# A lag of two tiles instead of three between ScalarE and VectorE, and GpSimd's sum ahead of its halving, in a CIN tower

### What does this kernel compute?

```
e   = stack of 32 gathered embeddings                 # (512, 32 fields, 32)
x1  = relu(einsum over (h, m): e[b,h,d] e[b,m,d] filter_0[h*32+m, n])      # (512, 128, 32)
x2  = relu(einsum over (h, m): e[b,h,d] x1[b,m,d] filter_1[h*128+m, n])    # (512, 128, 32)
z   = concat(x1, x2).sum(-1)                          # (512, 256)
h   = relu(concat(z, dense_ctx) @ W_top1 + b_top1)    # 272 -> 512
h   = relu(h @ W_top2 + b_top2)                       # 512 -> 256
y   = h @ W_top3
```

### Which lines change?

VectorE (and TensorE's banks for it) handles tile t − 2 instead of t − 3 while ScalarE handles tile t. In GpSimd's loop the sum of the preceding tile is written ahead of the halving of the tile's own.

```diff
-    LAG = 3
+    LAG = 2
...
-                    halve(DC * c + q)
                     if c + q > 0:
                         sum_up(DC * c + q - 1)
+                    halve(DC * c + q)
```

### Where does the old version spend its time?

The page is one execution under the profiler, slowest core; times in us unless marked ns, Lnnn a source line. Parts: engine busy times, 40 slices in busy tenths (PEclk is TensorE's granted clock), DMA queues, the critical chain, the costliest instruction groups (busy, mean ns, idle before and its releaser), DMA issues.

```text
span 888.5 us, 14442 instructions
## 1 busy us (share of the span) xinstructions
PE 835.9 (94%) x3605; PEld 670.4 (75%) x3605; DVE 760.4 (86%) x2392; ACT 766.1 (86%) x2582; POOL 667.5 (75%) x631
## 2 busy tenths in 40 slices
PE   0388999999999999999999999999999999999997
PEld 0156888878887888878887888878888888888773
DVE  0057999999999999989999999988999999999774
ACT  0458999999999999999999999999999999999862
POOL 6786888887797888888888888866676666667580
PEclk9999999999999999999999999999999999999999
DMA  9157667667666676668665776758666676765420
GB/s 268 27 131 198 139 163 170 155 152 172 158 158 142 159 174 158 156 146 186 153 163 132 171 169 156 162 134 186 150 149 156 161 163 150 163 144 105 90 54 0
DMA packets 56721, 131.51 MB, mean 148 GB/s; under 512 B 8684, under 2 KB 22028, under 8 KB 56541
## 3 DMA queue, kind: packets, MB, share of 16 engines
q0 software_dynamic: 22384, 68.70, 42.8%
q1 hardware_dynamic: 31324, 58.14, 19.7%
q10 hardware_dynamic: 2928, 3.76, 1.4%
HBM read 60.94 MB, written 5.15 MB: 74 GB/s over the span
## 4 chain that ended last, share of the span: by engine, by line
PE 82%; ACT 4%; POOL 4%; DMA 3%; DVE 3%; issue 2%; SPq 0%; DVEq 0%; POOLq 0%; ACTq 0%
PE ya L761 14%; PE ya L763 13%; PE ya L762 13%; PE yd L761 10%; PE yd L763 10%; PE yd L762 10%; ACT scaled L492 3%; POOL emb L315 3%; PE acc L761 3%; PE acc L763 3%; PE acc L762 3%; DVE acc L666 2%; DMA x<-xt_scratch 1%; DMA xb<-xt_scratch 1%; PE yd L895 1%
## 5 line engine op out<-in xcount | busy, mean ns | idle before, releaser
L492 ACT ACTIVATE scaled<-ya,emb 128x128 f32<-128x128 f32 x2312 | 663.6, 386 | 54.5 <-PE ya L763 48.3
L666 DVE SCALAR_TENSOR_TENSOR acc<-yd,emb,acc 128x128 f32<-128x128 f32 x1400 | 394.5, 341 | 7.2 <-PE yd L763 7.2
L338 POOL TENSOR_TENSOR quarter<-scaled 128x512 f32<-128x512 f32 x127 | 197.4, 1554 | 65.4 <-DMA scaled<-scaled 43.3
L761 PE MATMUL ya<-w_hi,prev_hi 128*128 128x512 f32 x578 | 228.1, 395 | 8.1 <-ACT scaled L492 6.3
L762 PE MATMUL ya<-w_lo,prev_hi 128*128 128x512 f32 x578 | 225.2, 390 | 0.0
L763 PE MATMUL ya<-w_hi,prev_lo 128*128 128x512 f32 x578 | 225.1, 390 | 0.0
L331 POOL DMA_DIRECT2D scaled<-scaled x127 | 119.9, 944 | 90.0 <-ACT scaled L492 80.6
L761 PE MATMUL yd<-w_hi,prev_hi 128*128 128x512 f32 x446 | 174.7, 392 | 0.6 <-DVE pooled_b L691 0.6
L763 PE MATMUL yd<-w_hi,prev_lo 128*128 128x512 f32 x446 | 173.6, 389 | 0.0
L762 PE MATMUL yd<-w_lo,prev_hi 128*128 128x512 f32 x446 | 173.6, 389 | 0.0
L315 POOL DMA_INDIRECT emb<-in_tbl,idx x128 | 137.0, 1070 | 28.6 <-issue 17.4
(11 more groups left out here) (103 smaller groups left out, 726.0 us busy)
## 6 DMA issues: line engine op xcount, KB each, us to landing
scaled<-scaled POOLq DMA_DIRECT2D x127, 512.0 KB, 6.8
xb<-xt_scratch SPq DMA_DIRECT2D x62, 512.0 KB, 5.8
x<-xt_scratch SPq DMA_DIRECT2D x62, 192.0 KB
xm<-xt_scratch SPq DMA_DIRECT2D x30, 256.0 KB, 2.9
emb<-in_tbl,idx POOLq DMA_INDIRECT x128, 4.0
scaled<-in_L_rec_filter SPq DMA_DIRECT2D x8, 256.0 KB, 7.2
xt_scratch<-xt_stage SPq DMA_DIRECT2D x7, 256.0 KB, 3.0
w_second_index_twice<-in_L_rec_filter ACTq DMA_DIRECT2D x2, 512.0 KB, 6.0
```

Source lines behind the costliest of these rows:

```text
L338: pool.tensor_tensor(four, piece[:, 0:C], piece[:, C:2 * C], ALU.add).then_inc(quartered, 1)
L492: op = act.activation(scaled[:, tile % PR, C * j + N * i:C * j + N * (i + 1)], ya[:, n % RA, N * i:N * (i + 1)], ACT.Copy, scale=scale_of( ...
L666: dve.scalar_tensor_tensor(after, y_part, scale_of(tile, HB * j + i), before, ALU.mult, ALU.add).then_inc(chained, 1)
L761: pe.matmul(dst, v_hi, m_hi, start=start, stop=False)
```

### What were the times without the change?

| | us |
|---|---|
| profiled execution | 890.34 |
| its span | 888.5 |
| TensorE busy | 835.9 (94%) |
| ScalarE busy | 766.1 (86%) |
| VectorE busy | 760.4 (86%) |
| GpSimd busy | 667.5 (75%) |
| TensorE busy in 110 to 840 | 726.8 of 730 |

### Did it help?

Run time went up by 34.2%.

The changed kernel took 1192.72 us (median of ten, 1185.69 to 1201.58) against 889.29 us, a ratio of 1.3417 with a 95% interval of 1.3371 to 1.3463. The profiled execution took 1201.1 us with a span of 1199.3.

What follows compares the result with a forecast made beforehand. GpSimd was taken to set the pace at 9.2 us per tile: 64.2 until the first halving, 1159 for 126 cycles, 35.0 behind the last, 1.8 between span and time, 1260 us; 1150 to 1360 in 8 cases of 10.

Steps and rivals of the forecast that it cites:

- GpSimd's landing and sum come into series and set the pace: In GpSimd's loop: landing plus sum with nothing overlapping, a cycle of about 9.2 us against TensorE's 6.26.
- VectorE's tile waits for its sum, and TensorE fills its three PSUM banks and waits too: In VectorE and TensorE: both wait, so GpSimd sets the pace at about 9.2 us per tile.
- A landing of about 6 us: In GpSimd's cycle: a halving's transfer lands in about 6 us, against a median of 6.8 before, with fewer transfers per microsecond.
- A sum of 3.2 us on average: In GpSimd's cycle: five banks take 3.85 us, about 2.5 without the middle instruction, on average some 3.2.
- The smaller lag takes one VectorE tile, 3.8 us, off the end and does nothing else: At the kernel's end: one VectorE tile less, 3.8 us at most, inside the error of the rest.
- The way to be not slower: a transfer that lands in 3 us or less when it is alone: In GpSimd's cycle: it stays under 6.26 us, about 886 us in all; chance 0.02 faster by over 1%, 0.03 within 1%.

### Why was the prediction right, and where it was wrong?

The main cause of the 303 us is the new order of two instructions in GpSimd's program. The sum of the preceding tile waits for that tile's transfer to land, and the next tile's transfer is issued only behind the sum, so landing and sum, which had overlapped, follow one another: 6.03 us from a transfer's issue to the first addition and 2.74 from there to the next issue, 8.77 us per tile instead of TensorE's 6.26. With this order alone, and VectorE still three tiles behind, the kernel took 1187.6 us, against 1192.7 for both parts and 889 before. The Trainium skill has the general form of it, in "DMA: Bandwidth & Descriptors", section "Rules for kernel authors": to overlap a DMA with compute, issue it early, compute, and wait for its semaphore late. This trace agrees, as GpSimd stood idle 475.3 us ahead of its first additions where that was 65.4 before.

- *GpSimd's landing and sum come into series and set the pace.* Right. The transfers have 52% of the chain that ended last and GpSimd 30%, and GpSimd stood idle 0.5 us in all ahead of the transfers' issues. With the loads that hold up the transfer of one tile in four cut to an eighth of their columns, the time from issue to first addition fell by 3.51 us in that tile and its cycle by 3.48; with VectorE not waiting for the sums at all, which leaves ScalarE's share out of the result, the kernel still took 1167.5 us.
- *VectorE's tile waits for its sum, and TensorE fills its three PSUM banks and waits too.* VectorE did wait, but TensorE stopped elsewhere: it waited 10.0 us in all for one of those banks, and 103.8 and 57.2 us for VectorE's split and running sum of the first layer, which stand behind the wait for the sum in VectorE's order. With the order alone, and the lag still three, it was the banks, 145.0 us. The time hangs on neither, as GpSimd sets the pace in both.
- *A landing of about 6 us.* Right as a mean, 5.9, and by luck. The forecast's 6 us was 6.8 with something off for less traffic, but three landings in four take about 4.6 us, close to the shortest of 4.5, and the fourth takes 9.6, issued among the loads of the next data. With the loads of the small product's rows cut to an eighth of their columns it took 5.8 in the mean, and the kernel 1103.9 us. Before, the same hold-ups lay inside the slack of a tile.
- *A sum of 3.2 us on average.* Too long, and this term is most of the miss from 1260 to 1193: it measured 2.74 us, and 126 × 0.46 = 58 us. The forecast took the durations of a sum that starts right behind the issue of a transfer, with 1.66 us for its first addition. In series the sum starts long after the issue, and that addition takes 1.29 us, which is 0.37 of the 0.46.
- *The smaller lag takes one VectorE tile, 3.8 us, off the end and does nothing else.* This step failed. The lag alone made the kernel 1079.0 us, 21% slower. GpSimd makes the sum of a tile behind the halving of the next, about when a VectorE that is two tiles behind wants it; TensorE then waits behind VectorE, ScalarE behind TensorE, and a later halving behind ScalarE, 7.77 us per tile. Without VectorE's wait for the sums, and ScalarE's share so left out of the result, the lag of two took 910.7 us. And the 3.7 us by which the end behind the last halving did become shorter came with the order alone as well, so they weren't the lag's. None of this shows in the time of the whole change, since GpSimd's own cycle, 8.77 us, is longer than that of this ring of waits.
- *The way to be not slower: a transfer that lands in 3 us or less when it is alone.* It didn't occur: the shortest of 127 was 4.5 us, before as after.

TensorE's granted clock, 1.00 before, was 0.90 from 400 to 800 us of the changed kernel. From 497.00 to 503.75 us it was 0.55, so for most of that stretch the lower of its two levels, 1.2 GHz; in the 7.00 us before, at 1.00, TensorE had been busy 5.02. It is a consequence of the waits: GpSimd's cycle took 6.75 us in the stretch at 0.55, and 7.22 two tiles later, with as many banks to sum and the clock at 1.00.

### What carries over to other kernels?

In an engine that runs in order, look at what each instruction waits for before two of them are swapped: an issue that moves behind a wait for the preceding transfer turns "landing or work, whichever is longer" into "landing plus work", for every turn of the loop. That more buffers wouldn't bring it back is argued and not shown: GpSimd waited only 0.5 us ahead of its transfers' issues, so it lacked no filled buffer, but no run had more of them. A smaller distance between two engines is only free if every value that crosses it is made earlier than the new distance wants it, sums from a third engine included. And two parts of a change don't add up when each gives the loop a longer cycle, as the longest decides: the lag alone made it 7.77 us and cost 189 us, the order alone 8.66 and 298, both together 8.77 and 303.

### What did the runs show of the hardware?

In the changed kernel the accumulating transfer of a halving landed in 4.6 to 4.7 us in the median in three tiles of four, 4.5 at least. In the fourth it took 9.6 in the median: there it is issued within 0.7 us behind one of the two loads of the small product's rows (`x16`), with a load of `xb`, the first layer's operand of 512 KB, just ahead of that. Each load of `x16` brings 192 KB, against 512 KB of the halving. Cut to an eighth of their columns they took 3.3 us less from the mean of those landings (9.1 to 5.8).

The source of that load has a broadcast of three copies as its outermost dimension. The Trainium skill says, in "DMA: Bandwidth & Descriptors", section "Rules for kernel authors", that such a dimension of c copies confines a DMA to at most c engines. The trace of the changed kernel agrees: at a halving issued at 519.1 us among these loads, from 522.0 to 523.5 us, the packets of this load were under way 3.1 at a time in the mean and those of the halving 13.2. By 524 us 98 of the halving's 128 packets were done, and the other 30 took until 528.3, 2.2 at a time, while the 16 DMA engines were busy 0.21 of the time. So a load that keeps few engines busy for long can hold up a transfer that is spread over many. That those 30 packets stood on the same few engines as the load is argued from these numbers; the trace names no engine for a packet.

GpSimd's addition of 128x512 took 1619 ns in the median before, and 1286 ns when it started after the landing (changed kernel). In the kernel before itself, the 94 additions that started within 0.5 us of the end of a DMA's issue on GpSimd took 1638 ns in the median and the other 33 took 1291, although another halving was still on its way during 32 of these. So it goes with the issue just ahead and not with a transfer in flight.
